# Four-layer network on one core: row sums of the first layer's window softmax moved from ScalarE to VectorE for batches 1 to 3, with a new merge order

**Trace summary.** The page is one execution under the profiler, slowest core; times in us unless marked ns, Lnnn a source line. Parts: engine busy times, 40 slices in busy tenths (PEclk is TensorE's granted clock), DMA queues, the critical chain, the costliest instruction groups (busy, mean ns, idle before and its releaser), DMA issues.

```text
span 1362.8 us, 23552 instructions
## 1 busy us (share of the span) xinstructions
PE 1224.4 (90%) x9123; PEld 719.1 (53%) x9142; DVE 899.4 (66%) x1855; ACT 693.7 (51%) x1678; POOL 305.7 (22%) x309
## 2 busy tenths in 40 slices
PE   7967878989997877799999989998899998899998
PEld 4534556767566553566666656754344332234565
DVE  4688644545677778467855767577388887684476
ACT  2553437857655410265346534553566665476721
POOL 1232450000236117411101102066122222001000
PEclk8978889999998886799989989999999999899999
DMA  7100213432004102251533363321331302001000
GB/s 234 49 1 1 65 61 110 124 93 63 22 19 77 25 26 88 72 112 59 115 92 104 107 157 93 107 64 36 62 61 16 70 15 51 11 0 31 1 8 24
DMA packets 65243, 86.11 MB, mean 63 GB/s; under 512 B 9838, under 2 KB 49518, under 8 KB 63470
## 3 DMA queue, kind: packets, MB, share of 16 engines
q1 hardware_dynamic: 61036, 76.21, 21.5%
q0 software_dynamic: 4096, 8.40, 2.2%
HBM read 62.10 MB, written 22.48 MB: 62 GB/s over the span
## 4 chain that ended last, share of the span: by engine, by line
PE 63%; issue 11%; DVE 9%; POOL 6%; DMA 6%; ACT 2%; SPq 2%; POOLq 0%; DVEq 0%; ACTq 0%
PE psB L419 30%; PE psA L419 27%; POOL slots_x L1918 4%; PE psB L423 4%; DMA arena<-scr2k 2%; PE psA L423 2%; DVE mx L1447 1%; ACT pbuf L1780 1%; DMA wA<-slots_x 1%; DMA arena<-scr1k 1%; DMA arena<-slots_x 1%; SPq L2022 1%; DVE arena L1076 1%; DMA wA<-in_moe 1%; DVE st L1156 1%
## 5 line engine op out<-in xcount | busy, mean ns | idle before, releaser
L1780 ACT ACTIVATE pbuf<-psA 128x512 f32<-128x512 f32 (+3 forms) x768 | 351.2, 489 | 231.9 <-PE psA L419 224.5
L1447 DVE TENSOR_REDUCE mx<-psA 128x1 f32<-128x512 f32 (+3 forms) x520 | 325.4, 661 | 93.7 <-PE psA L419 91.9
L419 PE MATMUL psA<-arena 64*64 64x128 f32 (+6 forms) x1504 | 192.1, 290 | 7.7 <-ACT pbuf L1780 1.8
L1694 ACT ACTIVATE pbuf<-psA,st,rq 128x128 f32<-128x128 f32 x256 | 113.5, 458 | 74.3 <-DVE st L1159 72.8
L419 PEld LDWEIGHTS psA<-arena 64*64 64x64 f32 (+3 forms) x1504 | 107.4, 132 | 78.8 <-ACT pbuf L1780 32.5
L419 PE MATMUL psB<-pbuf,arena 128*64 128x128 f32 (+4 forms) x1536 | 130.4, 388 | 2.4 <-ACT pbuf L1706 2.2
L419 PE MATMUL psA<-arena,w 96*128 96x512 bf16 (+4 forms) x320 | 110.9, 398 | 14.2 <-DMA arena<-scr2k 12.8
L419 PE MATMUL psA<-w_mdiagT,w_identb 128*128 128x128 bf16 x512 | 109.0, 222 | 0.0
L419 PE MATMUL psB<-xf,wA 128*128 128x128 f32 x624 | 92.4, 291 | 4.7 <-DMA wA<-in_moe 4.0
L1931 POOL DMA_INDIRECT tH<-slots_y,slot_i x64 | 63.6, 994 | 117.1 <-DMA slots_y<-tH 98.4
L419 PEld LDWEIGHTS psB<-xf,wA 128*128 128x128 f32 x624 | 80.3, 199 | 13.7 <-issue 6.4
(11 more groups left out here) (317 smaller groups left out, 2227.8 us busy)
## 6 DMA issues: line engine op xcount, KB each, us to landing
wA<-in_moe SPq DMA_DIRECT2D x39, 576.0 KB, 3.8
wA<-in_moe SPq DMA_DIRECT2D x39, 256.0 KB, 3.0
slots_x<-wA SPq DMA_DIRECT2D x20, 256.0 KB, 3.7
slots_y<-tH SPq DMA_DIRECT2D x18, 256.0 KB, 3.5
wA<-slots_x SPq DMA_DIRECT2D x15, 256.0 KB, 3.9
arena<-scr2k SPq DMA_DIRECT2D x48, 64.0 KB
scr1q<-arena SPq DMA_DIRECT2D x4, 384.0 KB, 5.1
scr1k<-arena SPq DMA_DIRECT2D x4, 384.0 KB, 5.7
```

What stands on the lines that cost most here:

```text
L419: return pe.matmul(out, lhsT, rhs, start=start, stop=stop, skip_group_check=True)
L1447: dv.tensor_reduce(m[:, t, h:h + c], maxb(lay, b, n)("mx", lay, b, n)[:, 0:c * k].rearrange("p (c k) -> p c k", c=c), AX.X, ALU.max) \
L1694: a = ac.activation(sm[:, k, :], S[:, P * k:P * k + P], ACT.Exp, bias=st[:, 4 + k:5 + k], scale=rq(b)[:, 4 * h + k, kv, x:x + 1], accum_ou ...
L1780: ac.activation(pb(lay, b, s, j)[:, 0:T - q0_], scoreb("ex", lay, b, s, j)[:, 0:T - q0_], ACT.Exp, bias=0.0, scale=1.0) \
```

**Timings so far.**

| | before |
|---|---|
| time, median of 3 runs | 1365.65 us (1364.81 to 1368.1) |
| the profiled execution | 1364.64 us, span 1362.8 us, mean granted clock 0.947 |
| TensorE (PE) busy | 1224.4 us, 90% |
| VectorE (DVE) busy | 899.4 us, 66% |
| ScalarE (ACT) busy | 693.7 us, 51% |
| GpSimd (POOL) busy | 305.7 us, 22% |
| first and last exponential of the window softmax | 70.9 and 474.3 us after the start |

**Task.**

```python
def _L0_attn_ref(x, wq, wk, wv, wo, q_norm_w, k_norm_w):   # 16 heads of 64, 4 kv heads, window 64
    ...
    scores = jnp.einsum('bqhd,bkhd->bhqk', q, k) / jnp.sqrt(jnp.float32(HD))
    mask = (i >= j) & (i - j < WIN)
    scores = jnp.where(mask, scores, -jnp.inf)
    attn = jax.nn.softmax(scores, axis=-1)
    y = jnp.einsum('bhqk,bkhd->bqhd', attn, v).reshape(B, T, H * HD)
    return y @ wo.T
...
x = x + _L0_attn_ref(xn, ...) + _L0_ffn_ref(xn, ...)   # the second is causal attention and a mixture of 8 experts with gelu
xn = _layernorm(x, axis=-1)
x = x + _L1_attn_ref(xn, ...) + _L1_ffn_ref(xn, ...)   # and so on for four layers
```

**Modification.** For batches 1 to 3 the exponentials no longer carry `accum_out`; VectorE sums the finished tile at the head of `nz` with one reduction over 128 x 512 elements, and waits for it before the reciprocal. Batch 0 stays as it is. The `MERGE` string is replaced by another one, over its whole length: the same steps of the same streams, interleaved in another way.

```diff
 MERGE = (
-    "11acl2al2cl2c2lclc2l3c2lc2l2cl2cl3cl2cl2cl2cl4cl3c3lb3cb2c3j2cj2bcbcbjc2j2cj3c5j3cbc2j2cjcb7cjlcjb4c"
...
-    "2c2bf2bgbkbfbgbck2bk2bf2bkbfbg2bkg2bck2bkbg2bfbc2bk2bfbkbfbcbfbkbfbkak2bfbg2bkbg2bfc2bk2b2g2bkbfg2bg"
...
+    "11acl2a2l2cl2clcl3c2l2c2l2cl2clcl2clcl3cl3cl2clclclc2lcb3cbjcjcjcjc2bcbcbj2c2jcj3c5j2cb2cjb2j11cjbcj"
...
+        def sums_by_scalar(b):
+            return b == 0
...
             def nz(b, i, x):
...
                 dv.wait_ge(*s_exp.at(*u))
+                if not sums_by_scalar(b):
+                    dv.tensor_reduce(st2(*u)[:, 0:4], Sm(*u), AX.X, ALU.add).then_inc(*vstep.up())
+                    dv.wait_ge(*vstep.now())
                 dv.reciprocal(rcp(*u), st2(*u)[:, 0:4]).then_inc(*s_rc.up(*u))
...
                 for k in range(4):
-                    a = ac.activation(sm[:, k, :], S[:, P * k:P * k + P], ACT.Exp, bias=st[:, 4 + k:5 + k],
-                                      scale=rq(b)[:, 4 * h + k, kv, x:x + 1], accum_out=st[:, k:k + 1])
+                    bias, scale = st[:, 4 + k:5 + k], rq(b)[:, 4 * h + k, kv, x:x + 1]
+                    if sums_by_scalar(b):
+                        a = ac.activation(sm[:, k, :], S[:, P * k:P * k + P], ACT.Exp, bias=bias, scale=scale, accum_out=st[:, k:k + 1])
+                    else:
+                        a = ac.activation(sm[:, k, :], S[:, P * k:P * k + P], ACT.Exp, bias=bias, scale=scale)
                 a.then_inc(*s_exp.up(*u))
```

More of the change, by code:

```diff
@@ L48 @@
-    "3b2ekb2e2bebekebebcbebe2kbe2bebebecb2ebkb2e2bebek2ek2ekebebke2beke2bekbebe2b2ebkb2ebabebebkb2e2bkb2e"
-    "bkb2e2bkbebekebebaebebkebebebebke2bekb2ebke2becbebkebaebe2b2e2bek2ebe2beke2b2ebek2bek2bk4ba2bc2kckdk"
-    "2c2bf2bgbkbfbgbck2bk2bf2bkbfbg2bkg2bck2bkbg2bfbc2bk2bfbkbfbcbfbkbfbkak2bfbg2bkbg2bfc2bk2b2g2bkbfg2bg"
-    "k2bk2bk2babgbfbab2kfkhcfg2hfkhkchachchag2ca2hihc2igcgich2ci2cicichi3cih2chc2ihcih4ci2ci2cici5c")
+    "11acl2a2l2cl2clcl3c2l2c2l2cl2clcl2clcl3cl3cl2clclclc2lcb3cbjcjcjcjc2bcbcbj2c2jcj3c5j2cb2cjb2j11cjbcj"
@@ new lines @@
+    "b4cjcjcjbc3j3cjblcj2cj2clclc4l2jb4jb3jbjcljbljlj2lc2jcjl3jl2jlj7l4cbj2cj5cl2bj2cjc2j7cblbl2j2cjc3j7c"
+    "3b3j3c2j4cj3cjb2l3jbjcjcjcb2jcj3cj3c3bj2c3jcjcj6c2j2b3jcj2cjcj2cj4c3lj2lj2l2jclcl3cl2jlcl2cl2c5lbcb2"
+    "j2cbjlcbcjl2cj2cjcjb3jbljcjb2cjbl2jl4jlb2jljb2jljl2b2l4jc2jlbajljajlb2jljblbljl3jl2jl3ja2jljcjbjdjdb"
+    "djb3d2jdj2ba3jbda3jbjb2ja3jbjb3jbj4ec2jba2jb2jcb3e4jae2jb2jb6jec3jejcejeajej2ej2eaecd2ea3ea2e2c2ece4"
+    "c7ed2e2c4ed3ec42ec2ecec3d4c2bcdbcbcb2dbc2bk2bkb2c2bd2bk2bdk2bd2bkbc2bk2bcbebkbebebk2bebkebebekb2e2bk"
@@ new lines @@
+    "bebe2bek2b2e2bkbec2beckb2ebde2bkebcbkbkbdbebc2be2bk2bdekce2bekbc2ec2bke2becbebke2bce2bebkbebebekbebe"
+    "kbebekb2ebke2bebebcb2e2ckbebecbecebcbekebebeke2bekebecekece2bcebcebe2be2bekebebekbebekbececekdbec2eb"
+    "3cbebecbeb2c2eck2e2b2e2beb2kedkdk2c2eck2ce2cdkbebebcbc2bk2bcbcbk2bc2bkbebecbcbe2cbckcedbebkbcbcbkbc2"
+    "bdcbkbk2bc2bcbkc2b2ebcke2bkb2e2bcecbebkc2bcbebkcbckb2ecbcbcekc2b2e2c2bkb2ebcbcebkbkbebececbcb2ebke2b"
+    "2ekbebkbcbcebec2becbcek2bkcbdebe2ckcecbebkebecbcbebkbebe3ce2bkbebcbe2c2b2eb2kebecbekbebecd2bce2bceke"
@@ new lines @@
+    "2bece2cbecebekbc2ek2bcecbe2becebek2cebekbebceceke2c2e3b2ekec2b2ebecbecb4c2e2be2kce2ckc4eke3cekdek2ec"
+    "2be2bebebk2bce2bk2bcbcbebebck2b2ekbebke2bk2bcebcbcbecbceck2bc2bke2bck2bckbeb2cke2bec2bc2bk2beck2b2ck"
+    "ebc2bcekbeb2c2b2cbekecbk2bce2bcbke2be2ckcebcececbebeb2e2bk2e2bk2ek2b2e2b2e2bekebebe2bekebebkebebe2b2"
+    "ekbk3bce2bek2beab2ekbeb2eb3ek2e2bk5bcb2ekb3ek5bkcbekb2ebek5bcebacek2b2a2bcbadckckdakbdbk2bk2bk2bk2bk"
+    "2bd2bk5bkbckd2bd2bk2bk4bebek2bebe2beke2beke2bkb2e2bkbebe2bke2bebe2beke2beke2bek2b2e2bkbebebk2bebebek"
@@ new lines @@
+    "becbkbebebkbebebkebebakb2ebd2bebkebebebek2b2ebke2bea2e2bkekebe2be2bebekbebekbebeke2bebekebed2be2bebk"
+    "2bekebebkbebedbebkbebe2bekebe2bek2b2eke2kebe3bke2beke2bekbebaebebkbebedke2b2eba2ebkb2ebkebebkbebebeb"
+    "debebke2bekb2ebde2bekbebeaebebkebebke2bekbedbebebab2ebke2beke2bekb2ebk2beb2ekbebecebc2bdkb2ebdeked2b"
+    "kebebke2bekb2ebke2b3e2bek2eke2b2e2b2e2bekebdebkb2ebke2beaebekbebebebcb2ebkbeb2e2bekbebeke2bekebe2b2e"
+    "2beke2b3e2bekb2ekebebebk2b3ebkbecbebeae2bekb2ebe2bek2ekebebkbebebeke2bekb2ekbebaebebkb2ebe2beke2beke"
@@ L54 @@
+    "2bekb2ebke2bedbebke2b2e2b2e2bek2ebkebebebkbebekbebebebk2e2baebebkebebebebk2e2babek2bcbkba2bk2bc3b2kc"
+    "kbcbf2cbkbgbkbk2bfg2bk2bfbgbkbfbf2bk2bakb2g2bk2bfbk2bfbcf2bk2bgbk2bgkbfbk2bgbfbkbc2babf2bkg2bkbfbgbk"
+    "bg2bkbcbk2bca2bfbgbkfkhfkchghkcgchkhfagchcachaci2h2c2i2cihgcicicih2chicichcichichci2ch2ci2ci2cici5c")
 class Semaphore:
```

**Estimate beforehand.** TensorE was taken as the limit where the change acts; 4 to 5 us won from its standstill plus 1 us from the new order gave 1360 us, between 1347 and 1374 us.

**Effect.** Slower: a run takes 1.1% more time than it did.

The changed kernel takes 1382.76 us (median of 9 runs, 1374.14 to 1386.01) against 1366.23 us for the kernel before in the same jobs. The ratio is 1.0109, with a 95% interval of 1.0084 to 1.0134 (the two medians alone would give 1.0121, inside that interval). The profiled execution took 1379.17 us (span 1377.4 us, mean granted clock 0.944). TensorE is busy 1229.9 us (before 1224.4), VectorE 936.7 (899.4), ScalarE 674.2 (693.7).

A forecast was written before the change was run, and what follows sets the result against it.

The forecast's parts named there:

- The new order reaches over all four layers, and no row prices it; I take 1 us of gain: Merge order across all four layers: 1 us of gain assumed, with a spread of about 10 us to either side.
- the rival's 8 us: VectorE takes reductions ahead of maxima TensorE and ScalarE need: about 8 us onto the path, 1374 us; chance of slower 0.28.
- VectorE has room: From 200 to 400 us VectorE idles about 92 us, enough for 48 new reductions of 33.1 us in all.
- The 39.4 us taken from ScalarE: Window softmax: 192 accumulator reads of 205 ns leave ScalarE, 39.4 us in all.
- the 34.8 us more: ScalarE's exponentials may shorten from 459 towards 278 ns, by up to 181 ns each, 34.8 us more.
- the way from biases to sums: For one softmax tile, the time from biases to sums falls from 2.66 us to 2.53 us, or 1.80 us.
- the 4 to 5 us of gain: A quarter to a third of TensorE's 15.7 us standing still, from 200 to 400 us, is won.
- the bank of scores comes free 0.8 to 1.5 us earlier: In the softmax, the scores' bank is released 0.8 to 1.5 us earlier, which helps the next scores.
- The 690 ns put down for the reduction: Each new VectorE reduction over 128x512 is priced like the row maxima, 690 ns, 33.1 us for 48.
- most of what ScalarE saves becomes idle time: ScalarE already waits 46.6 us for VectorE's biases, so most of its 39 to 74 us saved turns into idle time.
- TensorE limits the softmax stretch: From about 200 to 475 us TensorE is the limit: busy 184.3 of 200 us from 200 to 400 us.
- its 15.7 us of idle time: TensorE stands still 15.7 us from 200 to 400 us; only this and the order's effect elsewhere can move the end.

**Why the prediction was wrong.**

The forecast was 1360 us with a range of 1347 to 1374 and a chance of 0.28 for slower; the kernel took 1382.76 us, 1.1% more than before. Below, the softmax stretch is the part of the time from the first gelu of the first layer to the last multiplication of its window softmax, in which the change acts.

- **The main cause of the outcome is the new order outside the softmax stretch, and most of it is one passage.** With the sums on VectorE and the new order for the softmax stretch only, the kernel took 0.9989 times the time before (0.9963 to 1.0014). With the whole change, but steps 1540 to 1684 of 2585 in the old order, it took 1.0018 times (0.9997 to 1.0040), where the whole change takes 1.0109. These steps lead from the last gathers of the second layer to the first projections of the third. In the new order TensorE is busy only 2.58 of the 5 us after the last gather (4.60 before), runs the next 15 us at a granted clock of 0.61 to 0.70 (1.00 before), and the third layer's first query parts leave for memory 29.7 us after that gather (23.9 before). Four traces with the old order of the passage have 23.8 or 23.9 us for this, and three with the new one 26.5 to 31.0 us.
- **"The new order reaches over all four layers, and no row prices it; I take 1 us of gain" is the step that failed.** It was priced at -1 us with a spread of about 10 us. The new order with all sums left on ScalarE took 1.0067 times the time before, 9 us more, at the edge of that spread. The range ended at 1374 us, which is the rival's 8 us with nothing lost by the order; it had no room for a loss by the order on top. The trace of the changed kernel is 4.3 us behind before the first new reduction runs, and 9.1 us of the 14.6 us between the two traces arise in the last stretch, from 930 us on.
- **That VectorE has room, and that the place of its reductions decides, fits the runs, but the price of the other side was too low and its mechanism is not the one shown.** The forecast named as its rival that reductions go ahead of row maxima that TensorE and ScalarE wait for, for 8 us. With the sums on VectorE and every step in the old order, the kernel took 1.0076 times the time before, 10 us more. ScalarE's wait for the biases is as long there (57.4 us) as in the change (56.5 us), where the softmax stretch takes 273.3 us and not 291.0, so this wait does not tell the two apart; TensorE's waits for the tiles that VectorE has multiplied or copied out after turning do, in part (5.7 us before, 11.3 with the old order, 4.8 in the change). In the new order of that stretch most of the cost is gone: 2 to 5 us are left by the traces, none by the times. So the order was needed for the sums, and it was no gain on top of them.
- **The 39.4 us taken from ScalarE were mis-sized: it was 17.8 us.** The forecast added the accumulator reads of 205 ns (an instruction behind each exponential that writes out its sum) to the exponentials of 459 ns, but they overlap: a tile of four held ScalarE for 1.75 us and now holds it for 1.38 us. The exponential itself did not get shorter (463 ns), so the 34.8 us more that the forecast thought possible were nothing. The bare activation of 278 ns that it was compared with has no scale and bias for each partition.
- **With that, the way from biases to sums got longer, not shorter.** The forecast had 2.66 us going to 2.53 or 1.80 us for a tile; the traces show 1.86 us going to 2.18 us, so one ground for the 4 to 5 us of gain was false. The other, that the bank of scores comes free 0.8 to 1.5 us earlier, was 0.36 us (1.86 us to the last read before, 1.50 us to the last exponential now). The 690 ns put down for the reduction was nearly right (678 ns measured), and so was the sentence that most of what ScalarE saves becomes idle time: its wait for the biases grew by 16.9 us (39.6 to 56.5) where it saved 17.8.
- **That TensorE limits the softmax stretch was right, but its 15.7 us of idle time were taken as all that can move the time there.** That figure was read from 200 to 400 us only, at a granted clock of 1.00; over the whole stretch to 477 us TensorE stood still for 29.7 us, at a mean clock of 0.97. And time also moves by TensorE's clock. With the sums on VectorE and every step in the old order, 13.6 of the 20.2 us that the stretch grew were TensorE busy for longer with the same work, at a granted clock of 0.92 instead of 0.97 (one trace, of that kernel's slowest run).

What stays open is what in the order of the passage makes it slow. Two single differences were tried in it. With the third layer's first query and key copies put ahead of the second batch's normalisation, the ratio was 1.0079 and the first parts left 27.3 us after the last gather; with scores and attention values for TensorE put ahead of the gathered rows it was 1.0081 and 28.5 us. Both distances lie inside the 26.5 to 31.0 us of the unedited passage, and both intervals overlap that of the change. The 4 us lost ahead of the first gelu were not isolated by a run, but they are no chance of one trace: the first gelu comes at 204.5 to 206.4 us in the three traces with the old order there, and at 209.1 to 212.1 us in the eight with the new one. With only the passage put back, they and all else are worth 0.2%, with an interval that reaches just below zero. And whether the sums still add something within the whole new order (1.0067 without them, 1.0109 with them, intervals that overlap) is not settled either.

**What to carry to other kernels.**

A change that comes with a new global order is two changes: the order has to be priced as one of its own, with a wide spread that is added to the other terms of the range. Here the time was lost far from the edit, for the larger part where the stream goes through one narrow point (a gather, a normalisation, a trip through memory), so such places are worth a look as well. Before giving the difference of two traces a cause, take the same distance from every trace that has the same steps there: from the last gather to the first query parts the changed kernel's order took 26.5 to 31.0 us without an edit there, a spread wider than what two single edits there seemed to win. Before adding up the lengths of an engine's instructions, take the distance from start to start in the timeline: pieces of a fused operation may overlap. When a run takes a loss away, check by the waits of both kernels that it removed the cause: moving the third layer's copies ahead gave back the whole loss (ratio 1.0002) by hiding waits of 12.8 us that the kernel before had as well.

**What the runs showed of the hardware that was not expected.**

- A short standstill of TensorE can cost more than its length. In the changed kernel it had been busy 2.58 of the 5 us after the last gather of the second layer (4.60 before); then its granted clock was 0.61 to 0.70 for 15 us (1.00 before), and matmuls of the same shape took longer. From the groups by form of TensorE from that gather on, kernel before and changed kernel, each in its own fence:

```profile
L419 PE MATMUL psB<-xT,w_ones 128*128 128x512 f32 x2 | 1.1, 644 | 0.0
```

```profile
L422 PE MATMUL psB<-xT,w_ones 128*128 128x512 f32 x2 | 1.9, 1061 | 0.0
```

  The mean of these two goes from 644 to 1061 ns. TensorE then shows as busy 5.00 of 5.00 us while it does less, so a high busy share is no sign of a good stretch where the granted clock is under 1.00. The Trainium skill (TensorE: Matmul & The Clock Gate, "HAM oscillation — how this bites in real kernels") describes this with waits on transfers between groups of matmuls, after which the next group starts at the lower clock; this trace agrees, with the transfer of a gather, 2.59 us, on the chain ahead of the fall. How long the lower clock lasts differs between executions: with the same steps up to there, another run had 0.66 for 5 us and then 1.00.
- One more kernel had the last gather and addition of the second layer's rows six steps later in the order. There GpSimd came to the gathers only behind its splitting of the row maxima, TensorE had no matmul at all for 10 us (950 to 960 us), and the granted clock was 0.50, the lower of the two levels, 1.2 GHz. Moving that one step, with the load that follows it, took the ratio to the kernel before from 1.0109 to 1.0228, some 16 us more.
- The accumulator read behind an activation with a sum starts 0.35 us into an exponential of 0.46 us, and costs ScalarE 0.09 us of the 0.20 us that it lasts.
